# A megakernel of two layers: the feed-forward stage placed inside the first head group's schedule, expert splits behind the second norm, and gates inside the value tiles

**Profile.** The page is one execution under the profiler, slowest core; times in us unless marked ns, Lnnn a source line. Parts: engine busy times, 40 slices in busy tenths (PEclk is TensorE's granted clock), DMA queues, the critical chain, the costliest instruction groups (busy, mean ns, idle before and its releaser), DMA issues.

```text
span 1779.4 us, 26022 instructions
## 1 busy us (share of the span) xinstructions
PE 1670.4 (94%) x9512; PEld 1103.9 (62%) x9512; DVE 1114.6 (63%) x1723; ACT 943.0 (53%) x1913; POOL 760.7 (43%) x617
## 2 busy tenths in 40 slices
PE   5889999999999999999999999888999999999998
PEld 4866677676677676677676676667675334344443
DVE  6456655656655656655656656474646978879931
ACT  2246635646635636635636646430011867768864
POOL 1457935847835847845846847441001000000300
PEclk9989999999999999999999999988999999999999
DMA  3102001002101002101101100404001302213001
GB/s 135 31 13 60 30 18 31 31 13 60 30 18 31 30 13 60 30 18 31 30 13 36 31 18 24 151 1 80 4 1 25 54 15 48 37 20 55 25 2 48
DMA packets 34555, 62.37 MB, mean 35 GB/s; under 512 B 6656, under 2 KB 10112, under 8 KB 34432
## 3 DMA queue, kind: packets, MB, share of 16 engines
q1 hardware_dynamic: 34432, 60.72, 13.1%
HBM read 45.75 MB, written 2.10 MB: 27 GB/s over the span
## 4 chain that ended last, share of the span: by engine, by line
PE 73%; DVE 11%; ACT 9%; issue 3%; DMA 1%; SPq 1%; POOL 1%; ACTq 0%; DVEq 0%; POOLq 0%
PE cb L1547 8%; PE cb L1731 7%; PE big L228 7%; PE big L229 5%; PE big L230 5%; PE tb L1715 5%; PE cb L228 5%; PE tb L1532 5%; PE cb L229 4%; PE cb L230 4%; PE big L1496 4%; PE big L1630 3%; PE big L1497 3%; ACT prob L1201 3%; DVE part L868 3%
## 5 line engine op out<-in xcount | busy, mean ns | idle before, releaser
L1364 POOL TENSOR_TENSOR prob<-prob,prec 128x1024 f32<-128x1024 f32 (+7 forms) x256 | 316.0, 1253 | 211.2 <-DVE prec L837 211.1
L1034 DVE TENSOR_REDUCE mpart<-big 128x2 f32<-128x1024 f32 x256 | 310.6, 1224 | 67.4 <-PE big L1630 65.7
L1547 PE MATMUL cb<-pT,v 128*128 128x512 f32 (+3 forms) x768 | 311.3, 490 | 0.3
L1201 ACT ACTIVATE prob<-big,nmax 128x1024 f32<-128x1024 f32 (+7 forms) x256 | 188.8, 740 | 171.8 <-DVE nmax L887 165.3
L1300 ACT ACTIVATE prob<-tb 128x512 f32<-128x512 f32 x409 | 228.2, 597 | 81.8 <-PE tb L1715 70.7
L868 DVE SCALAR_TENSOR_TENSOR part<-big,qk_scales,part 128x512 f32<-128x512 f32 x240 | 179.9, 749 | 111.2 <-ACT part L1177 70.5
L887 DVE TENSOR_REDUCE nmax<-big 128x1 f32<-128x1024 f32 (+7 forms) x256 | 190.6, 751 | 69.5 <-PE big L1522 68.7
L1532 PE MATMUL tb<-ident,prob 128*128 128x128 f32 x1152 | 191.2, 276 | 12.1 <-ACT pT L1209 8.7
L228 PE MATMUL big<-kT_hi,qT_hi 128*128 128x512 f32 (+3 forms) x384 | 170.6, 444 | 26.0 <-ACT prob L1201 10.6
L1209 ACT ACTIVATE pT<-tb 128x512 f32<-128x512 f32 (+2 forms) x288 | 149.9, 526 | 74.5 <-PE tb L1532 73.6
L1630 PE MATMUL big<-kst,qst 48*128 48x512 f32 x512 | 177.0, 454 | 3.9 <-DVE mpart L1034 3.6
(11 more groups left out here) (232 smaller groups left out, 3223.0 us busy)
## 6 DMA issues: line engine op xcount, KB each, us to landing
st_codes<-in_qk_codes SPq DMA_DIRECT2D x40, 256.0 KB, 2.6
st_codes<-in_o_codes SPq DMA_DIRECT2D x32, 256.0 KB, 2.7
st_scales<-in_o_scales SPq DMA_DIRECT2D x32, 256.0 KB, 3.4
qst<-comp_hi SPq DMA_DIRECT2D x64, 64.0 KB, 2.4
kst<-comp_hi SPq DMA_DIRECT2D x64, 64.0 KB, 2.5
x<-in_x SPq DMA_DIRECT2D x4, 512.0 KB, 5.1
st_codes<-in_v_codes SPq DMA_DIRECT2D x8, 256.0 KB, 2.6
st_scales<-in_v_scales SPq DMA_DIRECT2D x8, 256.0 KB, 3.4
```

The source lines that it names most:

```text
L1034: V.tensor_reduce(mpart[:, m % 2, 2 * p:2 * p + 2, i, kc:kc + 1], bank[:].rearrange("p (h n) -> p h n", h=2), AXX, ALU.max, negate=True).t ...
L1201: A.activation(prob_tile(h, i), slot(step)[:, :(i + 1) * P], ACT.Exp, bias=nmax[:, k % NS:k % NS + 1], scale=1.0, accum_out=psums[:, k % N ...
L1364: G.tensor_tensor(p, p, prec[:, k % NS:k % NS + 1].to_broadcast([P, (i + 1) * P]), ALU.mult).then_inc(S["norm_done"], 1)
L1547: T.matmul(cb[u % 2][:, lo:], v0[:, g % 3, j], pT[:, n % NPT, lo:], start=j == 0, stop=j == CH * (c + 1) - 1).then_inc(S["step_done"], 1)
```

**Old kernel.**

| engine | busy us | share of the span | instructions |
|---|---|---|---|
| TensorE matmuls | 1670.4 | 94% | 9512 |
| TensorE weight loads | 1103.9 | 62% | 9512 |
| VectorE | 1114.6 | 63% | 1723 |
| ScalarE | 943.0 | 53% | 1913 |
| GpSimd | 760.7 | 43% | 617 |

**Reference program.**

```python
x = hidden_states                                   # (1, 1024, 512)
xn = layernorm(x)
# attention 0: 32 query heads, 8 key/value heads of 128, 4-bit codes with scales, rope, causal
q, k, v = (xn @ ((codes - 8) * repeat(scales, 128)) for each projection)
q, k = rope(q), rope(k)
o = softmax(q k^T / sqrt(128) + causal mask) v
x1 = x + o @ dequant(o_codes, o_scales)
# feed-forward 0: base weights plus 4 active low-rank experts of rank 8 (16 stored)
y = xn @ W_base.T + b_base
alpha = softmax(log(prior[active] + 1e-12) + (xn @ router_W.T + router_b)[active])
x1 = x1 + y + sum_e alpha_e * 2 * (xn @ A_e.T) @ B_e.T
xn = layernorm(x1)
# attention 1: 32 heads of 16, dense softmax; x2 = x1 + ctx @ ow + ob
# feed-forward 1: top 16 of 64 experts of rank 16
G = scatter(softmax(top_16(xn @ Wr.T)))
out = x2 + 2 * sum_k G_k * (xn @ A_k.T) @ B_k.T
```

**Patch.** The feed-forward stage of layer 0, its values and its first projections are no longer listed ahead of the groups; they are placed among the steps of group 0 by new tables (`START_...`), and the score rows and splits of group 0 have places of their own there. The weights `wb`, `lb` and `zgT` lie in other memory, so that key and query splits of group 0 wait only for the turned `zg` and the bias, and instead the exponentials of the score rows of head 1 and of the first half wait for the last feed-forward tile. The pieces staged first are the two of values and two of codes (before: one of codes, two of values, two of codes). The other tables have new numbers in all groups. In layer 1, GpSimd splits the expert weights only when the seventh tile of the second norm is normalised; the gates are computed between value tiles; and the early units of row maxima are spread otherwise, with none in the first four points of the last tile.

```diff
-        wb_f = sb("wb_f", [KT, HID]); wb_hi = sb("wb_hi", [KT, HID], F32R); wb_lo = sb("wb_lo", [KT, HID], F32R)
...
-        sb("room_for_v", [3656])
-        lb_f = sb("lb_f", [HID]); lb_hi = sb("lb_hi", [HID], F32R); lb_lo = sb("lb_lo", [HID], F32R)
...
+        sb("ahead_of_wb", [16640])
+        wb_f = sb("wb_f", [KT, HID]); wb_hi = sb("wb_hi", [KT, HID], F32R); wb_lo = sb("wb_lo", [KT, HID], F32R)
+        sb("ahead_of_lb", [36512 - 16640 - 3 * KT * HID])
+        lb_f = sb("lb_f", [HID]); lb_hi = sb("lb_hi", [HID], F32R); lb_lo = sb("lb_lo", [HID], F32R)
         zgT_hi = sb("zgT_hi", [TOK], F32R); zgT_lo = sb("zgT_lo", [TOK], F32R)
         scope.close()
...
-            if what == "S" and step[1] == 0:
-                s_index[step[2:]] = len(s_index)
+            if what == "S":
+                s_index[step[1:]] = len(s_index)
...
-        ROWS_AT = [9.8, 10.8, 7.8, 10.6, 5.1, 5.2, 6.8, 4.2, 19.5, 22.8, 21.2, 20.9, 11.6, 7.1, 15.2, 11.9, 30.5, 36.8,
-            32.5, 37.2, 24.5, 19.7, 26.5, 24.5, 49.2, 44.5, 47.2, 48.3, 38.2, 36.2, 35.5, 37.5]
...
-        SPLIT_AT = [1.2, -0.5, 3.9, 5.3, 7, 7.4, 17.1, 24.8, 33.1, 37.7]
-        VALUES_AT = [-0.5, 17.3, 19, 20.7, 21.1, 21.1, 32.3, 34.9]
-        CODES_AT = [14.7, 26.7, 37.1, 45.4, 56]
...
+        ROWS_AT = [8.8, 10.5, 7.5, 12.6, 4.3, 7.3, 6.4, 5.4, 17.5, 19.8, 22.2, 23.6, 10.6, 7.4, 11.5, 12, 29.5, 35.2,
+            32.8, 38.5, 25.2, 20.7, 26.9, 26, 46.9, 44.2, 48.8, 46, 39.8, 38.5, 35.8, 39.2]
...
+        SPLIT_AT = [0.3, 1, 3.3, 3, 7, 7.4, 17.8, 26.9, 33.2, 42]
+        VALUES_AT = [1.5, 14.3, 16, 19.1, 20.3, 21.4, 24.9, 28.6]
+        CODES_AT = [15.4, 27.8, 39.8, 44.7, 55.7]
...
+        START_VALUES_AT = [-8, -5.3, -3.4, -3, -3, -2.3, 0, 2]
+        START_PARTS_AT = [-2.2, -1.5, -0.8, -0.5, 0.5, 1.5, 1.9, 2.5, 2.5, 3.4, 3.8, 4.8]
+        START_SUMS_AT = [-2.3, -2.1, -1.7, -1.1, -0.4, 1.2, 1.3, 1.7, 2.6, 3.8, 4.9, 5.3]
+        START_CROSSED_AT = [-1.6, 0.1, 1.3, 3.6, 3.6, 5.3]
+        START_ROTATED_AT = [-0.9, -0.5, 1.4, 3.8, 4.7, 5.3]
+        START_SPLIT_AT = [4.2, 4.2, 4.5, 6.2, 4.5, 6.6]
+        START_ROWS_AT = [8, 10.2, 7, 12.3, 6.5, 6.5, 7.3, 5.4]
+        START_CODES_AT = [-8, -0.4]
 
         def schedule():
-            for piece in (("c", 0, RF), ("v", 0, 0), ("v", 0, 1), ("c", 0, 0), ("c", 0, 1)):
+            for piece in (("v", 0, 0), ("v", 0, 1), ("c", 0, RF), ("c", 0, 0)):
                 add_piece(start, *piece)
-            for t in range(NT):
-                add(layer, "V", 0, t)
-            add(layer, "Z")
-            first_units = [(0, s, b) for s in (RF, 0, 1) for b in (1, 0)]
-            for t in range(NT):
-                add(layer, "F", t)
-                if t < 6:
-                    add(layer, "P", *first_units[t], 0)
-                    add(layer, "A", *first_units[t], 0)
-                    if t:
-                        add(layer, "D", *first_units[t - 1])
-                        add(layer, "R", *first_units[t - 1])
-                    add(layer, "P", *first_units[t], 1)
-                    add(layer, "A", *first_units[t], 1)
-                elif t == 6:
-                    add(layer, "D", *first_units[5])
-                    add(layer, "R", *first_units[5])
-                    add_piece(layer, "c", 0, 2)
             for g in range(KVH):
...
+                else:
+                    for t in range(NT):
+                        place_step(START_VALUES_AT[t], "V", 0, t)
+                        place_step(t, "F", t)
+                    place_step(-0.9, "Z")
+                    for n, unit in enumerate((0, s, b) for s in (RF, 0, 1) for b in (1, 0)):
+                        for half in range(2):
+                            place_step(START_PARTS_AT[2 * n + half], "P", *unit, half)
+                            place_step(START_SUMS_AT[2 * n + half], "A", *unit, half)
+                        place_step(START_CROSSED_AT[n], "D", *unit)
+                        place_step(START_ROTATED_AT[n], "R", *unit)
...
-                    place_step(ROWS_AT[n], "S", g, *divmod(n, NT))
+                    early_row = g == 0 and n < NT
+                    place_step(START_ROWS_AT[n] if early_row else ROWS_AT[n], "S", g, *divmod(n, NT))
...
-                    place_step(SPLIT_AT[n], "C", g, s, b)
+                    place_step(START_SPLIT_AT[n] if g == 0 and n < 6 else SPLIT_AT[n], "C", g, s, b)
...
+                if g == 0:
+                    pieces += [(START_CODES_AT[n], ("c", 0, n + 1)) for n in range(2)]
...
-                engine.wait_ge(S["ar_evac"], NT)
+                engine.wait_ge(S["ar_evac"], NT - 1 + n)
...
 
             if g == 0:
-                engine.wait_ge(S["x_added"], NT)
+                engine.wait_ge(S["zgT_turned"], 2)
+                engine.wait_ge(S["bias0_added"], NT)
...
         def early_at(t, i):
 
             at, n = POINTS * t + i, len(early)
-            return [early[j] for j in range(n) if j * (POINTS * NT - 1) // n == at]
+            spread = POINTS * NT - 5
+            if at >= POINTS * (NT - 1):
+                at -= CH
+                if i < CH:
+                    return []
...
-                if 3 <= t < 3 + len(start):
-                    dequantise(start[t - 3][1])
+                if t % 2:
+                    dequantise(start[t // 2][1])
...
+            def gates_first():
+                V.tensor_tensor(sc1[:], sc2[:], sc[:], ALU.is_lt)
+                V.tensor_tensor(ssh[:], sc[:], top[:, :, 0, 0:1].to_broadcast([P, NT, EXP1]), ALU.subtract
+                                ).then_inc(S["ssh_done"], 1)
+
+            def gates_last():
+                dve.wait_ge(S["sex_done"], 1)
+                link(V.tensor_tensor(ssh[:], ssh[:], sc1[:], ALU.mult))
+                link(V.tensor_reduce(ssum[:], ssh[:], AXX, ALU.add))
+                link(V.reciprocal(srec[:], ssum[:]))
+                link(V.tensor_scalar(srec[:], srec[:], MOE_SCALE, None, ALU.mult))
+                link(V.tensor_tensor(gate1[:], ssh[:], srec[:].unsqueeze(2).to_broadcast([P, NT, EXP1]), ALU.mult))
+
             for t in range(1, NT):
                 values_out(t)
-                for half, stage in {1: [(0, 0)], 2: [(0, 1)], 3: [(0, 2)], 4: [(0, 3)], 5: [(1, 0)], 6: [(1, 1)],
-                                    7: [(1, 2), (1, 3)]}[t]:
-                    best(half, stage)
-            V.tensor_tensor(sc1[:], sc2[:], sc[:], ALU.is_lt)
-            V.tensor_tensor(ssh[:], sc[:], top[:, :, 0, 0:1].to_broadcast([P, NT, EXP1]), ALU.subtract
-                            ).then_inc(S["ssh_done"], 1)
-
-            dve.wait_ge(S["sex_done"], 1)
-            link(V.tensor_tensor(ssh[:], ssh[:], sc1[:], ALU.mult))
-            link(V.tensor_reduce(ssum[:], ssh[:], AXX, ALU.add))
-            link(V.reciprocal(srec[:], ssum[:]))
-            link(V.tensor_scalar(srec[:], srec[:], MOE_SCALE, None, ALU.mult))
-            link(V.tensor_tensor(gate1[:], ssh[:], srec[:].unsqueeze(2).to_broadcast([P, NT, EXP1]), ALU.mult))
+                if t <= 4:
+                    for stage in (2 * t - 2, 2 * t - 1):
+                        best(stage // 4, stage % 4)
+                elif t == 5:
+                    gates_first()
+                elif t == 6:
+                    gates_last()
...
+                    if g == 0 and (i < CH or h == 1):
+                        act.wait_ge(S["x_added"], NT)
...
+            pool.wait_ge(S["xn_ready"], NT + CH + 3)
             split_experts(0, KT)
             pool.wait_ge(S["oproj_done"], NT * KVH)
```

More of the change, by code:

```diff
@@ L105, in build_program @@
         z = sb("z", [NT, ER]); zg = sb("zg", [NT, ER])
+        scope.close()
+        scope = ExitStack()
+        sb = tiles(scope)
+        sb("ahead_of_wb", [16640])
+        wb_f = sb("wb_f", [KT, HID]); wb_hi = sb("wb_hi", [KT, HID], F32R); wb_lo = sb("wb_lo", [KT, HID], F32R)
+        sb("ahead_of_lb", [36512 - 16640 - 3 * KT * HID])
+        lb_f = sb("lb_f", [HID]); lb_hi = sb("lb_hi", [HID], F32R); lb_lo = sb("lb_lo", [HID], F32R)
         zgT_hi = sb("zgT_hi", [TOK], F32R); zgT_lo = sb("zgT_lo", [TOK], F32R)
@@ L283, in build_program @@
-        CROSSED_AT = [14.1, 21.8, 32.8, 34.2, 39.4, 42.2, 44.9, 46.5, 52.2, 56]
-        ROTATED_AT = [13.4, 19.1, 28.4, 34.5, 39.3, 40.2, 42, 46.2, 53, 54.3]
-        SPLIT_AT = [1.2, -0.5, 3.9, 5.3, 7, 7.4, 17.1, 24.8, 33.1, 37.7]
-        VALUES_AT = [-0.5, 17.3, 19, 20.7, 21.1, 21.1, 32.3, 34.9]
-        CODES_AT = [14.7, 26.7, 37.1, 45.4, 56]
-        OUT_CODES_AT = [11.1, 24, 35, 49.7]
-        VALUE_CODES_AT = [18.3, 30.3]
-        EARLY_AT = [43.8, 47.8, 50.8, 54.8]
+        ROWS_AT = [8.8, 10.5, 7.5, 12.6, 4.3, 7.3, 6.4, 5.4, 17.5, 19.8, 22.2, 23.6, 10.6, 7.4, 11.5, 12, 29.5, 35.2,
+            32.8, 38.5, 25.2, 20.7, 26.9, 26, 46.9, 44.2, 48.8, 46, 39.8, 38.5, 35.8, 39.2]
@@ new lines, in build_program @@
+        PARTS_AT = [7.5, 14.5, 14.5, 15.8, 28.3, 31.3, 31.6, 33.6, 37.7, 40.1, 40.3, 41.3, 41.8, 42.7, 43.3, 49.2, 50.3,
+            53.7, 54.5, 56]
```

(30 more changed lines are left out.)

**Forecast.** TensorE, busy in 94% of the span, was taken to bound the kernel, with gains from its holes and low-clock stretches. 10 + 4 + 3 = 17 us, from 1780.8 to 1764 us, range 1750 to 1779.

**After the run.** Run time went down by 2.8%.

The changed kernel takes 1730.12 us (median of 4 runs, 1728.88 to 1742.16), the kernel before in the same comparison 1784.04 us (4 runs); the ratio is 0.9722 with a 95% interval of 0.9679 to 0.9765. That is faster than the forecast of 1764 us, and outside its range. The profiled execution has a span of 1726.6 us, 52.8 under the 1779.4 of before.

What follows compares the result with a forecast made beforehand.

Steps and rivals of the forecast that it cites:

- the zero: Ordinary steps of the eight groups: their new tables were counted as no gain, with a few us either way.
- The start: Start and group 0: values staged first and splits between feed-forward tiles give 10 us, of 15.6 at most.
- both waits that were named: TensorE's start: 4.5 us waiting for value codes and scales, and 4.0 and 1.9 us idle behind the feed-forward stage.
- The second mechanism: Behind the feed-forward stage: splits placed between its tiles avoid idle time and low clock, worth 4.0, 1.9, 4.0 and 1.2 us.
- The second norm: Layer 1's norm: with GpSimd's expert splits behind it, small operations take under 0.3 us each, giving 4 us.
- The gates: First gated hidden tile: gates calculated during the value tiles cut TensorE's wait of 4.2 us, giving 3 us.
- The rival that I named: Eight groups: VectorE and ScalarE rows wait for each other, each group losing 3.3 us, total 1790 us; chance of slower 0.06.

**Why the prediction was wrong.**

The forecast was 1764 us, 17 under the 1780.8 of before, from three terms: 10 us at the start, 4 at the second norm, 3 at the gates, and nothing for the new places of the ordinary steps in the eight groups. The kernel came to 1730 us.

**The step that failed is the zero.** "The new tables of the eight groups' ordinary steps I count as zero." The main cause of the gain is just these tables. With them put back to the old ones and all else of the change kept, the kernel takes 1766.7 us in place of 1730.1; put alone into the kernel before, they bring it to 1757.2 us from the 1787.8 measured beside it. The six middle groups take 796.6 us with the old places and 775.3 with the new in every kernel that had either whole set and whole exponentials, within 0.6 us and apart from 1.7 us where the clock fell. There was a measure of what was to be had: TensorE was idle for 33 us in these six groups, in waits of at most 1.1 us each, and these 33 are 30% of its 109 us in the whole span. I looked only at the windows in which the diff added new steps, and took numbers in a table, which can't be costed by reading them, for numbers that do nothing. The range should have left room for a part of those 33 us.

**Why the tables help.** The score rows, projections and values take turns in two banks of scores, and TensorE waits for the maximum and exponential of the row two steps back. With both of these cut to 128 columns from the second group on, the old tables take 775.9 us and the new 763.5 in the six groups, so 9 of the 21.3 us hang on these two operations, which give the banks back. The other 12 aren't isolated; what the trace shows beside them is less waiting for copied turns (6.8 to 0.7 us) and for scaled sums, and more for normalised probabilities. And the recorded idle time fell by 12.2 us only: the other 9.1 show as less busy time at the same 3829 matmuls. That a stop costs more than its recorded wait would explain it, but isn't shown.

**The start: both waits that were named went, and the second was replaced by another as long as the tables were old.** I took 4.5 us for a wait for staged values that would go, and of 11.1 us of idle time and half clock behind the feed-forward stage the half, 10 in all. The first 60 us have 38.64 us of busy TensorE in place of 34.05, so the first has its size. TensorE waited there for VectorE to copy the router's products out, which stood behind the staged pieces in VectorE's order: 6.7 us before, 2.2 after. The change also stages one piece less there and puts them behind every second of the eight router tiles, where five stood behind the last five, and which of these did it wasn't tested. The second mechanism is there: with the splits of keys and queries put back behind the last feed-forward tile, group 0 ends 6.1 us later, 1.7 of them half clock. But with the new start and the old tables, TensorE was still idle for 4.7 us of the 40 behind the stage, after 5.9 before, and the half clock took 3.4 us after 5.1: a wait of 3.4 us for split queries had gone, and one of 3.0 for normalised probabilities had come. The start with old tables ends group 0 at 245.1 us, 8.0 before the 253.1 of the kernel before, close to the 10 forecast; new tables alone give 5.9; both give 18.8. The parts do not add, 4.9 us come only of both, 1.7 of them half clock.

**The second norm: the mechanism and the size were right, and a part was given back.** The forecast took 4 us away by moving GpSimd's splits of the expert weights behind the norm. The small operations of the norm fell from 2.27 to 0.17 us, and the stage from 28.7 to 20.8 us; 3.4 us of the 28.7 were half clock, so 4.5 are left for the 4. With the splits let go early again, this stage is 7.8 us longer, 3.4 of them half clock, and the next one 5.1 us shorter, 3.4 of them half clock, so the hold is worth 2.7 us net. What was given back: beside the moved splits, the eighth normalised tile takes 4.22 us for 0.54, and TensorE waits 1.9 us for the turned tile behind it. This is a matter of how the operations happen to meet: in the kernel with the late splits of group 0, which holds the expert splits back too, the same tile took 1.69 us and the wait didn't come, and by that execution the hold is worth 4.0 us.

That VectorE and GpSimd block each other only in some operations is seen in the same stretch: an operation with one input in the accumulation banks takes 0.68 or 0.75 us beside the same GpSimd work, as it does elsewhere. Three operations of 4 columns took 1.40, 2.27 and 2.28 us before, and each ended within 0.03 us of the end of a GpSimd split of 2.33 to 2.40 us. The Trainium skill, "SBUF — State Buffer", section "SBUF: two separate sides", says it as a rule: the pair of ports that both engines share is an exclusive lock; a GpSimd operation, or a VectorE operation that runs in a 2-port mode or has two inputs in SBUF (this one only against a GpSimd operation that reads SBUF), whichever starts first, keeps it for its whole instruction, and the other stands still. By that rule, the trace agrees: the three waited for the end of a split and didn't run at a slower rate. The 4.22 us are more than one GpSimd operation, though: they reach over the rest of a split and two fills of 0.95 us.

**The gates: right.** The wait for the first gated hidden tile fell from 4.2 to 1.4 us, 2.8 for the 3 forecast. With the new gates and the expert splits let go early, as before, the stage of router, values and gates takes 61.2 us for 63.7, with 5.1 us of half clock in both.

Without the tables the sum was near: 1764 forecast for a change that was taken to be the other parts, and 1766.7 us measured when only these are in. That it is so near is luck in part. The kernel before took 1787.8 us beside it and not 1780.8, and the two profiled executions differ by 13.9 us, 2.8 of them half clock: 8.0 from the start for the 10 forecast, 7.7 from the stages of norm, gates and experts for the 7, and 1.7 lost elsewhere. The rival that I named, each group losing 3.3 us by its new places, had the right place and the wrong sign: each of the six middle groups gained 2.8 to 4.8.

**What to carry to other kernels.**

Where engines walk one list in order, idle time of many waits under a microsecond is a measure of what a new order can give: sum it over the repeated stage before giving the order the value zero, and widen the range by it. It isn't a strict bound, since here 9.1 of the 21.3 us gained had not been recorded as idle. In this kernel the tables of an order were one thing, not a set: one choice of half the new tables cost 40 us against all old ones, so such tables are best taken over or tuned as a whole. And contention that is moved off one chain is to be followed to where it lands, with the clock taken off: 7.8 us shown at the norm were 4.4 without the half clock, and 2.7 with what was given back.

**What the runs showed of the hardware.**

TensorE's clock fell to half also where the engine was hardly idle, and in other places in each run. In the kernel before with only the tables new, the two windows up to the end of such a stretch in attention 1 are

```profile
1563.70:1583.70 20.00, 19.14 (x173) 7.53 (x165) 18.66 (x21) 15.95 (x31) 0.00 (x0) 1.00 0.46 75
1583.70:1600.80 17.10, 17.10 (x97) 5.86 (x96) 9.51 (x10) 8.79 (x16) 0.62 (x1) 0.50 0.34 56
```

17.1 us at 1.2 GHz, behind 20 us at 2.4 GHz in which TensorE was busy for 19.1. In the kernel with the splits of group 0 put late, the longest stretch and the 20 us ahead of it are

```profile
1301.70:1321.70 20.00, 16.72 (x68) 10.88 (x68) 10.62 (x12) 2.89 (x6) 3.41 (x8) 0.91 0.07 21
1321.70:1345.60 23.90, 23.90 (x132) 7.75 (x131) 14.21 (x13) 12.57 (x24) 3.95 (x3) 0.50 0.46 85
```

23.9 us at 1.2 GHz, with TensorE busy in all of them, behind a window in which it was idle for 3.3 us of 20 and at half clock for 3.4. It costs 12 us, more than any single term of the forecast. The longest stretch in the profile of the changed kernel is 6.8 us, and its four runs still spread over 13 us. What sets these off isn't shown.

In the kernel with only half of the tables new, in groups 1 to 6 the clock was at half in eight stretches, 34 us in all, where the kernel before and the changed one had none. So the waits seem to cost twice there, once as idle time and once, 17 us as half of these 34, at the lower clock.
